# FFN tile loop: row moments of the tile after next moved behind the scaling of h's second chunk

**Trace summary.** The page is one execution under the profiler, slowest core; times in us unless marked ns, Lnnn a source line. Parts: engine busy times, 40 slices in busy tenths (PEclk is TensorE's granted clock), DMA queues, the critical chain, the costliest instruction groups (busy, mean ns, idle before and its releaser), DMA issues.

```text
span 1203.9 us, 17474 instructions
## 1 busy us (share of the span) xinstructions
PE 1073.4 (89%) x5665; PEld 504.8 (42%) x5665; DVE 1026.2 (85%) x2032; ACT 441.3 (37%) x738; POOL 537.0 (45%) x529
## 2 busy tenths in 40 slices
PE   5476999999999487699999999999999999999997
PEld 3142443443444233244444444444444444444443
DVE  5787988988987876798999999989989989999984
ACT  1324465465466242332333333323323323333331
POOL 4213646636644545343534434435435435344351
PEclk8777999999999688799999999999999999999999
DMA  5743344344234343233322322322333233223232
GB/s 207 251 163 90 111 154 126 106 160 124 94 125 108 101 146 116 97 82 77 91 71 75 98 70 73 91 76 76 83 77 85 74 76 92 74 75 94 67 78 58
DMA packets 192903, 123.20 MB, mean 102 GB/s; under 512 B 143960, under 2 KB 159072, under 8 KB 192608
## 3 DMA queue, kind: packets, MB, share of 16 engines
q1 hardware_dynamic: 192000, 121.67, 35.4%
q10 hardware_dynamic: 864, 1.05, 0.2%
HBM read 57.68 MB, written 19.66 MB: 64 GB/s over the span
## 4 chain that ended last, share of the span: by engine, by line
DVE 61%; PE 16%; issue 13%; ACT 4%; DMA 3%; POOL 2%; DVEq 1%; SPq 0%; ACTq 0%; POOLq 0%
DVE ham L1596 5%; DVE h L1593 5%; DVE nm L932 5%; DVE h L1619 4%; DVE h L1612 4%; PE bank L567 3%; DVE hrc L1608 3%; DVE hs L1605 2%; DVE f_lt L1214 2%; DVE f_lt L1219 2%; PE bank L642 2%; PE bank L1502 2%; DVE f_lt L1216 2%; DVE xc L1271 2%; PE bank L646 2%
## 5 line engine op out<-in xcount | busy, mean ns | idle before, releaser
L1486 PE MATMUL bank<-gate_up,qf 128*128 128x512 f16 (+1 forms) x2304 | 464.2, 363 | 12.7 <-DMA qf<-xhl 11.1
L1486 PEld LDWEIGHTS bank<-gate_up,qf 128*128 128x128 f16 x2304 | 225.9, 98 | 249.4 <-DMA qf<-xhl 11.5
L1502 PE MATMUL bank<-down_w,h_across 128*128 128x512 f16 x1056 | 235.0, 381 | 20.3 <-DVE xc L1271 15.8
L1438 POOL TENSOR_TENSOR h<-h,hsn 128x512 f32<-128x512 f32 (+1 forms) x96 | 93.3, 987 | 229.6 <-DVE hsn L1638 229.6
L1502 PEld LDWEIGHTS bank<-down_w,h_across 128*128 128x128 f16 x1056 | 101.4, 98 | 149.9 <-issue 33.2
L1542 ACT ACTIVATE bank<-h 128x512 f32<-128x512 f32 (+1 forms) x96 | 54.3, 566 | 246.2 <-DVE h L1612 246.2
L1446 POOL TENSOR_TENSOR h_parts<-h,h_parts 128x512 f16<-128x512 f32 (+1 forms) x96 | 101.9, 1075 | 0.0
L1533 ACT CAST h_parts<-h 128x512 f16<-128x512 f32 (+1 forms) x96 | 56.0, 583 | 102.5 <-POOL h L1438 102.5
L620 PE MATMUL bank<-woh,ohl 128*128 128x512 f16 x256 | 82.3, 388 | 11.0 <-DVE xr L942 8.3
L932 DVE TENSOR_REDUCE nm<-bank 128x4 f32<-128x512 f32 x128 | 80.9, 681 | 2.8 <-PE bank L583 2.8
L1619 DVE SCALAR_TENSOR_TENSOR h<-bank,h 128x512 f32<-128x512 f32 (+1 forms) x96 | 61.6, 642 | 24.0 <-ACT bank L1542 24.0
(11 more groups left out here) (172 smaller groups left out, 1690.7 us busy)
## 6 DMA issues: line engine op xcount, KB each, us to landing
xc<-in_x_dram SPq DMA_DIRECT2D x8, 1024.0 KB, 5.3
qs<-qh SPq DMA_DIRECT2D x64, 128.0 KB
xr<-in_x_dram SPq DMA_DIRECT2D x8, 1024.0 KB, 5.2
x_after_attention<-xr SPq DMA_DIRECT2D x32, 256.0 KB, 2.9
xc<-x_after_attention SPq DMA_DIRECT2D x32, 256.0 KB, 2.9
yr<-x_after_attention SPq DMA_DIRECT2D x32, 256.0 KB, 2.9
out_dram<-yr SPq DMA_DIRECT2D x32, 256.0 KB, 2.0
qs<-ql SPq DMA_DIRECT2D x32, 128.0 KB
```

The costliest lines, as they stand in the source:

```text
L1438: g.tensor_tensor(blocks(hb[p][:, a:b]), blocks(hb[p][:, a:b]), per_block(hsn[:, a // BLK:b // BLK], WIDE[c] // BLK), ALU.mult).then_inc(s ...
L1486: m = mm(bank[2 * c + half][:, 0:WIDE[c]], xt[:, a, :], w[:, kt, col:col + WIDE[c]], start=n == 0, stop=n == 3 * KT - 1)
L1502: m = mm(bank[7][:], across(ft, h), w[:, ft, :], start=ft == 0 and n == 0, stop=ft == FT - 1 and n == 2)
```

**Starting point.**

- time of the kernel, median of 3: 1208.55 us
- the profiled execution: its own time, its span: 1205.7 us, 1203.9 us
- busy over the span: PE, DVE, ACT, POOL: 1073.4, 1026.2, 441.3, 537.0 us
- first FFN matmul: 475.53 us
- 800 to 900 us (FFN): PE, DVE, ACT, POOL busy: 97.00, 90.95, 31.81, 42.49 us
- granted TensorE clock there: 1.00
- 700 to 1150 us, mean of one of the moments' one-column operations: L1214, L1216, L1219, L1223: 951, 805, 1007, 650 ns
- the other ones: L1215, L1218, L1221: 146, 154, 154 ns

**Task.**

```python
def fp4_quant_dequant(x):                      # blocks of 16 along the last dim
    scale = jnp.max(jnp.abs(xb), axis=-1, keepdims=True) / 6.0
    scale = jnp.maximum(scale, jnp.float32(1e-12))
    xn = xb / scale
    idx = jnp.searchsorted(_MID, jnp.abs(xn))
    q = _GRID[idx] * jnp.sign(xn) * scale
...
gate = fp4_linear(x, w_gate)                   # x: layernorm of the attention's output, 512 wide
y = fp4_linear(x, w_up)
h = jax.nn.silu(gate) * y                      # 1408 wide
return fp4_linear(h, w_down)
...
x = x + jnp.tanh(g_ffn[0]) * _L0_ffn_ref(_layernorm(x, axis=-1), ...)
```

**Patch.** The sum is the same; the order in which four engines do it differs. On DVE, `stats` of tile i+2 moves from ahead of `scales` to after `h_scaled` of chunk 1. POOL's `rstd` moves behind the three operations on the next tile's x. ACT's `centred` moves from ahead of the first `silu` to between `h_abs` of chunk 1 and the third `silu`. On SP the transpose of the next tile's x is issued ahead of the load of a later tile's row.

```diff
@@ SP
+                if i < last:
+                    tiles.transposed(sp, *nxt(j, p), i + 1)
                 if i + 3 <= last:
                     sp.wait_ge(s["xn_ok"], count(*nxt(j, p), 1, 1))
                     tiles.load(sp, *nxt(j + 1, p))
-                if i < last:
-                    tiles.transposed(sp, *nxt(j, p), i + 1)
@@ GpSimd
                     h_parts(*prev(j, p), i - 1)
-                if i + 2 <= last:
-                    tiles.rstd(pool, j + 1, p)
                 if i < last:
                     tiles.scaled(pool, *nxt(j, p))
                     tiles.back(pool, *nxt(j, p))
                     tiles.low(pool, *nxt(j, p), i + 1)
+                if i + 2 <= last:
+                    tiles.rstd(pool, j + 1, p)
@@ ScalarE
                         h_high(*prev(j, p), i - 1, c)
-                if i + 2 <= last:
-                    tiles.centred(act, j + 1, p, i + 2)
                 silu(j, p, i, 0)
...
                 h_abs(j, p, i, 1)
+                if i + 2 <= last:
+                    tiles.centred(act, j + 1, p, i + 2)
                 silu(j, p, i, 2)
@@ VectorE
                     result(*prev(*prev(j, p)))
-                if i + 2 <= last:
-                    tiles.stats(dve, j + 1, p)
                 if i < last:
                     tiles.scales(dve, *nxt(j, p))
                 hidden(j, p, i, 0)
...
                 h_scaled(j, p, i, 1)
+                if i + 2 <= last:
+                    tiles.stats(dve, j + 1, p)
                 h_rounded(j, p, 1)
```

**After the run.** New time over old: 0.9733, so faster.

The kernel took 1175.45 us (median of 4 runs, 1174.32 to 1177.44) against 1208.31 us before (median of 4): a ratio of 0.9733, 95% interval 0.9715 to 0.975. The profiled execution took 1174.66 us, its span is 1172.9 us; of before, 1205.7 and 1203.9 us.

A forecast was written before the change was run, and what follows sets the result against it. TensorE does nearly all of the FFN loop's time but is paced by VectorE. 20 us in the loop, 9 us of wait and perhaps 2 us of slow clock, together 30 to 32, less 1, gave 1178 us, range 1172 to 1189.

The forecast's parts named there:

- the step that the forecast put at 20 us: FFN loop: TensorE no longer waits for VectorE's rounding of the next x, 0.78 us for each of 26 tiles.
- the path from h's last chunk to the rounding of the next x: VectorE's FFN loop: the moments leave this path, where they cost over 4 us a tile beside GpSimd's work.
- The start of the FFN: Tile 2's load needed only later: 9 us of TensorE's 11.10 us wait gone, perhaps 2 us of slow clock.
- some 2 us of slow clock: FFN's start: TensorE, after its wait, ran 17.10 us instead of 14.42 at a low clock; perhaps 2 us saved.
- The moments at 1.7 us in the new place: VectorE's FFN loop: moments at about 1.7 us, as GpSimd has finished the next x and waits there.
- VectorE's loop at 20.6 us: FFN loop: VectorE's time per tile after the change, under TensorE's 21.38 us, so TensorE sets the pace.
- some 2 us in which VectorE stands idle for ScalarE's first silu: FFN loop: the first silu still follows GpSimd's parts of h, giving VectorE some 2 us of idle time back.
- counter-case: FFN loop: VectorE waits for first silu, moments and h's scaling collide with GpSimd; some 23 us, kernel near 1225; slower 0.03.
- 1 us for waits that could not be seen: Whole kernel: 1 us taken off the summed saving of 30 to 32 us for waits not seen.

**Why the prediction was right.**

The forecast was 1178 us, in 1172 to 1189; the kernel took 1175.45 us, 32.9 us less than before.

- **The main cause: VectorE's row moments no longer run beside GpSimd's work on h, where they took 4.52 us a tile instead of 1.66.** This was the step that the forecast put at 20 us, 0.78 us for each of 26 tiles. In the FFN loop TensorE was paced by VectorE at 22.16 us a tile, where TensorE's own work needs 21.38. The trace shows 20.4 us saved over 29 tiles, 21.38 us each after the change. With the moments left in their old place, but their steps on two columns rewritten so that they are not stretched, the kernel took 1185.99 us, 22.1 us less than before. With the moments in the new place and 2.46 us of work added to them, it took 1222.72 us, 14.6 us more than before. So it is the length that pays, and the new place pays because GpSimd is idle there. The forecast also has the moments leave the path from h's last chunk to the rounding of the next x; that by itself pays nothing in the loop.
- **The start of the FFN.** The forecast: VectorE no longer stands 7.5 us for the row of tile 2, TensorE waits 9 us less for tile 1 and is spared some 2 us of slow clock. TensorE's wait went from 11.10 to 1.97 us (9.1 us). The matmuls behind it took 14.43 us instead of 17.10, and it was 14.5 instead of 16.9 us to the next product (2.4 us): before, the granted clock was 0.50 from 501.05 to 506.00 us, the lower of its two levels (1.2 GHz), and in the changed kernel it was 1.00 (2.4 GHz) from 492.83 to 507.40 us. The new order in the first tile alone gave 9.8 us and not all 11.5, since a loop paced by VectorE takes some of it back. With that and the moments unstretched in their old place in the loop, the kernel took 1175.92 us, as long as the changed one within the spread of the runs.
- **The moments at 1.7 us in the new place.** They take 1.66 us.
- **VectorE's loop at 20.6 us.** The kernel with 2.46 us of added work in VectorE's loop ran at 22.92 us a tile, so some 20.5 us without it. The number is right, but in part by luck, for it is not made of what the forecast counted. The forecast counted some 2 us in which VectorE stands idle for ScalarE's first silu. In the kernel with the added work, where VectorE sets the pace, it stood idle there for 0.26 us a tile. In place of the idle time came something that the sum did not have: the scales of x, moved up by the change, run beside GpSimd and are stretched in their turn, by 1.53 us a tile there and by 1.69 us in the changed kernel. The forecast's counter-case named collisions with GpSimd, but of the moments and of h's scaling, not of these steps. The stretch used up time in which VectorE would have waited for the silu anyway, so both together, 1.8 us, came near the 2 us of the forecast. Had VectorE been stretched as much at a place without such a wait, the loop would have been 20.6 + 1.5 = 22.1 us long (an estimate), over TensorE's 21.38, and nearly all of the gain in the loop would have been gone.
- **The size.** The terms came to 30 to 32 us, less 1 us for waits that could not be seen. In the trace the loop saved 20.4 us and the start 11.5. No unseen wait came: TensorE has no gap from the gate and up of its second tile on until the last down product. The 1 us was wrong; the other 2 us or so lie between the two profiled executions (31.0 us apart) and the medians (32.9 us apart), and no row shows them.
- **SyncE's new order**, a part of the diff that the forecast gave no price, is worth nothing that the runs show: without it the kernel took 1175.26 us.

The Trainium skill, page "SBUF — State Buffer", section "Who interferes with whom", says that a VectorE instruction with two SBUF inputs, or a scalar one in a two-port mode, contends with GpSimd for a port pair that one of them holds for its whole instruction. The traces agree: a one-column sum of two tensors took 0.16 us with GpSimd idle and 0.95 us (mean) beside it, and in the changed kernel a 32-column scalar operation with one SBUF tensor ended within 0.03 us of GpSimd's instruction. Whether such an operation ran in a two-port mode, no row shows.

**What to carry to other kernels.**

Where VectorE and GpSimd work side by side, look in the trace for VectorE instructions that are tiny and yet take about as long as GpSimd's: price them by the same line where GpSimd is idle. Such a step can be moved to where GpSimd waits, or, if it is one column wide, written with the second column as its scalar operand, which needs no new order. The scalar operand is no cure for wider steps: the 32-column step at L1247 has one and went from 273 to 909 ns. Before moving a step, look at what slides into the old place. And an engine's order in the first round of a loop deserves its own look: a wait for data needed only two rounds later cost TensorE 9 us here.

**What the runs showed of the hardware.**

- A scalar operand in place of the second tensor kept the one-column steps from being stretched: 204 to 214 ns beside GpSimd (146 to 1007 ns before). The Trainium skill, page "DVE: scalar operands, raw-bit mode, write accounting and state across instructions", section "1. Scalar operands", says that such an operand does not take up the second tensor stream; the times of the one-column steps agree with it. With GpSimd idle, at the FFN's start, they take 0.20 to 0.21 us too, so the form is a little dearer than the two-tensor form, which takes 0.15 to 0.16 us there.
- Not every VectorE instruction beside GpSimd was stretched: one-column scalar steps with constants stayed at 154 ns beside it in the kernel before (L1218, L1221) and the reciprocal of 32 columns at 353 ns in the changed one, while the 32-column multiplication two steps behind it (L1252) went from 176 to 1094 ns.
- No slowing of GpSimd by these collisions shows: its subtraction for h's low part (L1446) started 1.12 us ahead of its next instruction in the loop before (905.37 to 906.49), beside the stretched moments, and 1.11 us ahead of it in the last tile (1187.50 to 1188.61), where VectorE has no such step. Its multiplication of h took 987 ns on average before and 985 ns after.
- After 11.10 us of idle time TensorE took 17.10 us for 72 matmuls that otherwise take 14.42, with a granted clock of 0.50 in the first 5 us; after 1.97 us it took 14.43, at 1.00.
